# Features and exponentials in half tiles, a later norm of y, the quotient ahead of the residual, and Wq in quadrants

**Profile.** How to read it: one execution, slowest core, us unless ns; L and a number is a source line. 1 busy time by engine, 2 the same in 40 slices (tenths; PEclk the granted TensorE clock), 3 DMA queues, 4 the chain that set the end, 5 groups by cost and what they waited for, 6 DMA issues and landing times.

```text
span 3073.0 us, 54223 instructions; the slowest of 8 cores (3032.2 to 3073.0 us)
## 1 busy us (share of the span) xinstructions
PE 2733.5 (89%) x17982; PEld 1520.4 (49%) x18310; DVE 1532.7 (50%) x3099; ACT 1141.6 (37%) x1542; POOL 548.7 (18%) x300
## 2 busy tenths in 40 slices
PE   1899999978888888873399999999969999999999
PEld 1566666656666666641144444444424444444444
DVE  3656565545565555553265544555644333333333
ACT  1566666655555555551144444444410000000000
POOL 1111111003444443442000000000121211112211
PEclk9999999999999999996699999999989999999999
DMA  9655555355767667659633444334774544555443
GB/s 185 166 131 131 131 134 143 104 108 151 199 186 197 182 182 195 171 160 129 117 100 101 117 114 114 102 105 110 152 177 165 178 165 164 177 185 177 173 165 123
DMA packets 346000, 458.49 MB, mean 149 GB/s; under 512 B 209772, under 2 KB 275708, under 8 KB 333444
## 3 DMA queue, kind: packets, MB, share of 16 engines
q1 hardware_dynamic: 327284, 395.47, 47.0%
q0 software_dynamic: 9232, 25.97, 5.2%
q10 hardware_dynamic: 9216, 33.56, 2.7%
HBM read 249.69 MB, written 180.36 MB: 140 GB/s over the span
## 4 chain that ended last, share of the span: by engine, by line
PE 77%; DVE 6%; issue 5%; ACT 5%; SPq 4%; DMA 2%; DVEq 0%; ACTq 0%; POOL 0%; POOLq 0%
PE pc L1257 21%; PE pc L1219 20%; PE pc L1158 9%; PE pc L1150 5%; PE pc L1176 5%; ACT arena L487 4%; PE pa L1257 3%; PE pa L1219 3%; PE pf L1046 3%; SPq L391 3%; PE pf L1088 3%; DMA hscr<-arena 2%; PE pa L1108 1%; PE pa L1067 1%; DVE bnst L609 1%
## 5 line engine op out<-in xcount | busy, mean ns | idle before, releaser
L1219 PE MATMUL pc<-arena 128*128 128x512 bf16 x3010 | 684.6, 381 | 94.3 <-DVE arena L893 50.8
L1257 PE MATMUL pc<-arena 128*128 128x512 bf16 x3010 | 668.3, 381 | 21.2 <-DVE arena L937 12.6
L487 ACT ACTIVATE arena<-pf 128x1024 bf16<-128x1024 f32 x512 | 523.7, 1023 | 362.3 <-PE pf L1088 197.6
L1219 PEld LDWEIGHTS pc<-arena 128*128 128x128 bf16 x3072 | 300.5, 98 | 457.3 <-issue 98.0
L1158 PE MATMUL pc<-arena 128*128 128x256 bf16 x3584 | 436.8, 274 | 65.9 <-DVE arena L639 65.0
L1257 PEld LDWEIGHTS pc<-arena 128*128 128x128 bf16 x3072 | 300.8, 98 | 383.8 <-issue 23.5
L1158 PEld LDWEIGHTS pc<-arena 128*128 128x128 bf16 x3584 | 351.8, 98 | 137.3 <-issue 69.4
L998 DVE SCALAR_TENSOR_TENSOR arena<-pc,arena 128x512 f32<-128x512 f32 x192 | 132.8, 691 | 433.4 <-PE pc L1257 420.3
L917 DVE SCALAR_TENSOR_TENSOR arena<-pc,arena 128x512 bf16<-128x512 f32 x256 | 176.8, 691 | 275.2 <-ACT arena L576 157.5
L1382 POOL TENSOR_TENSOR arena<-arena,ctxT 128x1024 f32<-128x1024 f32 x64 | 150.8, 2376 | 611.3 <-DMA arena<-x1scr 611.3
L1176 PE MATMUL pc<-arena 128*128 128x512 bf16 x934 | 231.0, 379 | 6.0 <-DMA arena<-arena 1.3
(11 more groups left out here) (110 smaller groups left out, 2577.3 us busy)
## 6 DMA issues: line engine op xcount, KB each, us to landing
arena<-x SPq DMA_DIRECT2D x64, 1024.0 KB, 7.3
hscr<-arena SPq DMA_DIRECT2D x128, 512.0 KB, 2.9
arena<-hscr SPq DMA_DIRECT2D x64, 1024.0 KB, 5.6
x1scr<-arena SPq DMA_DIRECT2D x32, 1024.0 KB, 4.3
arena<-x1scr SPq DMA_DIRECT2D x32, 1024.0 KB, 9.3
out<-arena ACTq DMA_DIRECT2D x64, 512.0 KB, 4.4
xqscr<-arena SPq DMA_DIRECT2D x16, 1792.0 KB, 8.8
arena<-xqscr SPq DMA_DIRECT2D x16, 1792.0 KB, 11.3
```

What stands on the lines that cost most here:

```text
L487: act.activation(qk[f % 4], PF[:, :], AF.Exp).then_inc(s_exp, 1)
L1219: i_m = pe.matmul(bank, wt[:, dc, :], mv[:, dc, :], start=(first and dc == 0), stop=(dc == 3), skip_group_check=True)
L1257: i_m = pe.matmul(bank, wt[:, i, :], mv[:, i, :], start=(first and i == 0), stop=(i == 15), skip_group_check=True)
```

**Timings so far.**

| | before |
|---|---|
| time, median of 3 runs | 3075.02 us (3073.74 to 3080.13) |
| profiled execution, its own time | 3074.6 us |
| its span, slowest core | 3073.0 us |
| spans of the 8 cores | 3032.2 to 3073.0 us |
| TensorE busy | 2733.5 us (89%) |
| VectorE busy | 1532.7 us (50%) |
| ScalarE busy | 1141.6 us (37%) |
| GpSimd busy | 548.7 us (18%) |
| 150 to 400 us (K and V): TensorE, VectorE, ScalarE busy | 240.8, 151.0, 167.3 of 250 us |
| 900 to 1,100 us (Q, attention, output projection): the same | 175.7, 118.4, 114.0 of 200 us |
| one exponential (L487, 128x1024), ScalarE | 1,023 ns |
| one residual (L765, 128x512), VectorE | 691 ns |
| one copy of a projection (L494, 128x512), ScalarE | 592 to 595 ns |

**Task.**

```python
# layer 1: linear attention with exponential features, H=16 heads of 64, F=256 features
h = layernorm(x)
q, k, v = h @ Wq + bq, h @ Wk + bk, h @ Wv + bv          # each (8192, 16, 64)
q_prime = exp(einsum('bnhd,df->bnhf', q, wq_feat))
k_prime = exp(einsum('bnhd,df->bnhf', k, wk_feat))
D_inv = 1 / (einsum('bnhf,bhf->bnh', q_prime, k_prime.sum(axis=1)) + 1e-6)
context = einsum('bnhf,bnhd->bhfd', k_prime, v)
x = x + einsum('bnhf,bhfd,bnh->bnhd', q_prime, context, D_inv).reshape(b, n, 1024) @ Wproj + bproj
# layer 2: top-1 expert of 8, chosen once for each sequence
y = layernorm(x)
e = argmax(y.mean(axis=1) @ Wr + br)
x = x + relu(y @ W1[e] + b1[e]) @ W2[e] + b2[e]
```

**Change tried.** Each step now has 16 half parts k. A tile of features is made, exponentiated and counted in two halves of 512 columns, one bank of PF each; features wait for the exponential two halves back, and context and attention still run for a whole tile, at odd k. The plan tables place the projection groups by half parts, and the output projection's pieces are cut in two by `PLAN_P`. y's rstd comes at k = 1 in place of i = 0, and its norm in four calls of 512 columns (k = 4, 5, 8, 9) in place of two of 1,024. On VectorE the quotient stands ahead of the residual, residuals stand in parts 0, 2, 5 and 6, and the statistics of the new x come ahead of the projection's chain. Wq is loaded in four quadrants, each once its part of Wk has been used, and its combinations are spread over four parts; the first two groups wait for the load alone. The diff, without the counts that only follow from the halves and without `feat_q`, which is halved like `feat_k`:

```diff
@@ -267,15 +267,21 @@
-    PLAN_A = [[(0, 1), (1, 1)], [(0, 2), (1, 2)], [(0, 6), (1, 6)], [(0, 5)],
-              [(1, 5), (0, 7)], [(1, 7), (0, 4)], [(1, 4), (0, 3)], [(1, 3)]]
-    PLAN_B = [[], [(0, 1), (0, 2)], [], [(0, 6), (0, 5)], [], [(0, 7)], [], [(0, 4), (0, 3)]]
+    PLAN_A = [[(0, 1)], [(1, 1)], [(0, 2)], [(1, 2)], [(0, 6)], [(1, 6)], [(0, 5)], [],
+              [(1, 5)], [(0, 7)], [(1, 7)], [(0, 4)], [(1, 4)], [(0, 3)], [(1, 3)], []]
+    PLAN_B = [[], [], [(0, 1)], [(0, 2)], [], [], [(0, 6)], [(0, 5)],
+              [], [], [(0, 7)], [], [], [], [(0, 4)], [(0, 3)]]
+    PLAN_P = [(0, 0, 4), (0, 4, 8), None, None, (1, 0, 4), (1, 4, 8), None, None,
+              (2, 0, 4), (2, 4, 6), None, (2, 6, 8), (3, 0, 4), (3, 4, 8), None, None]
     T_END = 2 * NG + NH + 4
-    def plan(T, i):
+    def plan(T, k):
         if T < 2 * NG:
-            return PLAN_A[i]
-        return PLAN_B[i] if T < 2 * NG + NH else []
+            return PLAN_A[k]
+        return PLAN_B[k] if T < 2 * NG + NH else []
     def unit_kind(T):
...
@@ -475,16 +481,27 @@
         def apply(L, src, t):
             act.wait_ge(s_nm, L + 1)
             act.activation(xn_block(L, t), src[:, t * D:(t + 1) * D]
-                           .rearrange("p (dc k) -> p dc k", k=128) if L < NH
-                           else src[:, t * D:(t + 1) * D],
+                           .rearrange("p (dc k) -> p dc k", k=128),
                            AF.Identity, bias=nmr[L % 2][:, t:t + 1],
                            scale=rstd[L % 2][:, t:t + 1]).then_inc(s_ap[L % 2], 1)
-        def exp(f):
-            act.wait_ge(s_ft, f + 1)
-            if f >= 4:
-                act.wait_ge(s_cx, f - 3)
-            act.activation(qk[f % 4], PF[:, :], AF.Exp).then_inc(s_exp, 1)
+        def apply_y(L, src, q):
+            t = q // 2
+            act.wait_ge(s_nm, L + 1)
+            i_y = act.activation(xn[L % 2][:, q * 512:q * 512 + 512],
+                                 src[:, q * 512:q * 512 + 512],
+                                 AF.Identity, bias=nmr[L % 2][:, t:t + 1],
+                                 scale=rstd[L % 2][:, t:t + 1])
+            if q % 2 == 1:
+                i_y.then_inc(s_ap[L % 2], 1)
+
+        def exp(hf):
+            f, h = hf // 2, hf % 2
+            act.wait_ge(s_ft, hf + 1)
+            if hf >= 8:
+                act.wait_ge(s_cx, hf - 7)
+            act.activation(qk[f % 4][:, h * 512:h * 512 + 512], PF[:, h * 512:h * 512 + 512],
+                           AF.Exp).then_inc(s_exp, 1)
         def snap_ab(T, b, n):
             if n == 1:
...
@@ -520,27 +537,27 @@
         ln_rstd(2)
         ln_rstd(3)
         for T in range(T_END + 1):
-            for i in range(8):
-                if T == 0 and i == 2:
+            for k in range(16):
+                if T == 0 and k == 4:
                     ln_rstd(4)
-                if T == 1 and i == 2:
+                if T == 1 and k == 4:
                     ln_rstd(5)
+                if 2 <= T < 2 * NG + 2 + NH:
+                    exp(16 * (T - 2) + k)
+                for b, n in plan(T, k):
+                    snap_ab(T, b, n)
                 if 37 <= T and T - 37 < NH:
                     L = NH + T - 37
-                    if i == 0:
+                    if k == 1:
                         ln_rstd(L)
-                    if i in (2, 4):
-                        if i == 2 and L >= NH + 2:
+                    if k in (4, 5, 8, 9):
+                        if k == 4 and L >= NH + 2:
                             act.wait_ge(s_yst[L % 2], 16 * ((L - NH) // 2))
                             act.wait_ge(s_ysum, 2 * (L - NH - 1))
-                        if i == 2 and L < NH + 2:
+                        if k == 4 and L < NH + 2:
                             act.wait_ge(s_tx[L % 2], 16 * (NH // 2))
-                        apply(L, xB[(L - NH) % 4], i // 2 - 1)
-                if 2 <= T < 2 * NG + 2 + NH:
-                    exp(8 * (T - 2) + i)
-                for b, n in plan(T, i):
-                    snap_ab(T, b, n)
-                if 2 <= T < NH - 4 and i == 4:
+                        apply_y(L, xB[(L - NH) % 4], k - 4 if k < 8 else k - 6)
+                if 2 <= T < NH - 4 and k == 9:
                     ln_rstd(T + 4)
         act.wait_ge(s_rdve, 5)
...
@@ -627,6 +644,23 @@
                 bn(u, xA[u % 3], q)
                 if q % 2 == 1:
                     aggr(u, q // 2)
+
+        c_wq = {}
+
+        def wcombine_q(step):
+            W = WA
+            if step == 0:
+                dve.wait_ge(s_wq, 64)
+                c_wq[0] = mark(dve.tensor_tensor(W["s3"], W["11"], W["21"], ALU.subtract))
+            elif step == 1:
+                dve.wait_ge(s_d, c_wq[0])
+                c_wq[1] = mark(dve.tensor_tensor(W["21"], W["21"], W["22"], ALU.add))
+            elif step == 2:
+                dve.wait_ge(s_d, c_wq[1])
+                c_wq[2] = mark(dve.tensor_tensor(W["s2"], W["21"], W["11"], ALU.subtract))
+            else:
+                dve.wait_ge(s_d, c_wq[2])
+                dve.tensor_tensor(W["s4"], W["12"], W["s2"], ALU.subtract).then_inc(s_wc, 1)
         def wcombine(W, s_in):
             dve.wait_ge(s_in, 16)
...
@@ -796,8 +830,12 @@
                     statsA(5, range(4))
                 if T == 1 and i == 3:
                     ln_nmr(5)
-                if T == 2 * NG and i == 1:
-                    wcombine(WA, s_wq)
+                if T == 2 * NG - 1 and i >= 6:
+                    wcombine_q(i - 6)
+                if T == 2 * NG and i == 0:
+                    dve.wait_ge(s_const, 16 * N_CONST)
+                if T == 2 * NG and i < 2:
+                    wcombine_q(i + 2)
                 if 2 <= T < NH - 4:
                     if i in (0, 1):
                         statsA(T + 4, [i])
@@ -811,15 +849,19 @@
                     xcombine(T // 2 + 1, i - 2)
                 if i == 1 and 37 <= T < 37 + NH:
                     ln_nmr(NH + T - 37)
-                for b, n in plan(T, i):
+                if proj and i in (3, 7):
+                    L = NH + u_p
+                    dve.wait_ge(s_res, 4 * u_p + (2 if i == 3 else 4))
+                    for q in ((0, 1) if i == 3 else (2, 3)):
+                        bn(L, xB[u_p % 4], q)
+                    aggr(L, 0 if i == 3 else 1)
+                for b, n in plan(T, 2 * i) + plan(T, 2 * i + 1):
                     if n in (2, 3, 4, 7):
                         if kind == "v":
                             chain_v(T, b, n)
                         else:
                             chain_kq(T, b, n)
                 if i % 2 == 0:
-                    if proj:
-                        residual(u_p, i // 2)
                     f = 8 * (T - 2) + i - 1
                     if 0 < f < FB:
                         context_add(f // 2)
@@ -827,12 +869,8 @@
                             context_final(f // 2 - 8 * (NG - 1))
                     elif FB < f < 2 * FB:
                         quotient((f - FB) // 2)
-                if proj and i in (3, 7):
-                    L = NH + u_p
-                    dve.wait_ge(s_res, 4 * u_p + (2 if i == 3 else 4))
-                    for q in ((0, 1) if i == 3 else (2, 3)):
-                        bn(L, xB[u_p % 4], q)
-                    aggr(L, 0 if i == 3 else 1)
+                if proj and i in (0, 2, 5, 6):
+                    residual(u_p, {0: 0, 2: 1, 5: 2, 6: 3}[i])
         c_pad = mark(dve.memset(prod8[0:8, 1024:1032], 0.0))
         dve.wait_ge(s_d, c_pad)
...
@@ -1031,66 +1069,66 @@
     def pe_prog(pe):
-        def feat_k(f):
+        def feat_k(hf):
+            f, tt = hf // 2, hf % 2
             g, p, half = f // 16, (f % 16) // 2, f % 2
-            if f % 16 == 0:
+            if hf % 32 == 0:
                 for b in range(2):
                     pe.wait_ge(s_c11[b], 2 * g + 1)
                     pe.wait_ge(s_c12[b], 2 * g + 1)
                     pe.wait_ge(s_c21[b], 2 * g + 1)
                     pe.wait_ge(s_c22[b], 2 * g + 1)
-            if f >= 1:
-                pe.wait_ge(s_exp, f)
-            for tt in range(2):
-                c = half * 256 + tt * 128
-                i_f = pe.matmul(PF[:, tt * 512:tt * 512 + 512], KT[g % 2][:, p, c:c + 128],
-                                wkf[:, :], start=True, stop=True)
-            i_f.then_inc(s_ft, 1)
-
-        def context(f):
+            if hf >= 2:
+                pe.wait_ge(s_exp, hf - 1)
+            c = half * 256 + tt * 128
+            pe.matmul(PF[:, tt * 512:tt * 512 + 512], KT[g % 2][:, p, c:c + 128],
+                      wkf[:, :], start=True, stop=True).then_inc(s_ft, 1)
+
+        def context(hf):
+            f, tt = hf // 2, hf % 2
             g, p, half = f // 16, (f % 16) // 2, f % 2
             P = f // 2
-            if f % 16 == 0:
+            if hf % 32 == 0:
                 for b in range(2):
                     pe.wait_ge(s_c11[b], 2 * g + 2)
                     pe.wait_ge(s_c12[b], 2 * g + 2)
```

(125 more changed lines are left out.)

**Effect.** Faster: a run takes 1.7% less time than it did.

The changed kernel took 3,024.32 us (median; lowest 3,020.49) against 3,075.02 us before: ratio 0.9834, 95% interval 0.9815 to 0.9852. Executions in which one die stood at a lower clock than the other are left out of every ratio and every trace, which leaves one execution of the last experiment's kernel, too few for a ratio; a median in microseconds is one of all executions. The profiled execution took 3,035.81 us, its slowest core (core 3) 3,034.2 us.

The account below looks back on a forecast made before the run. TensorE was taken to bound the attention stages, with only idle time ahead of its matmuls to win. -28 -4 -54 +29 -6 = -63 us gave 3,012 us, between 2,985 and 3,040 with 8 chances in 10.

Parts of the forecast that it names:

- K and V steps: From 80 to 760 us: halves remove 28 of 35 us of TensorE's exponential waits; Wq by quadrants, loaded earlier, gives -4.
- Q steps, exponentials: From 760 to 1,250 us: 24.3 us of exponential waits go; with the quotients' waits 41.5 us, -54 in 16 pairs.
- Q steps, quotients: From 760 to 1,250 us: 17.2 us go, the quotient no longer behind a 0.69 us residual; counted within the -54.
- The last chain operation ends 1.8 us later: Q steps: statistics before the chain and quotient before the residual delay every second step's first features, +29 us.
- The last steps, without projection groups: End of the attention stages: the quotient gains some 6 us there.
- The way to slower: VectorE's longer queue holds up every step by some 5 us; 32 steps give back 160, about 3,140 us; slower: 0.06.
- After the attention stages: Past about 1,380 us: the change was said to act only in the attention stages, with no term for the rest.

Follow-up runs that it names:

- the last experiment's kernel: Whole exponentials, y's early norm and statistics behind the projection's chain put back together in the changed kernel; no ratio, router's first matmul at 1,382.8 us (before: 1,392.2).

**Why the prediction came close and where it missed.**

The forecast was 3,012 us, 63 us less; measured were 3,024 us, 51 us less. The main cause of the gain is that TensorE's waits for exponentials and for quotients went away. The main reason that it is not larger is one reordering on VectorE: with the statistics of the new x put back behind the projection's chain, and nothing else, the router started 43 us earlier still and the kernel took 2,987.87 us (0.9696 of before, against 0.9834).

**K and V steps: 28 us for halved exponentials and 4 us for Wq.** Right, and the size came out, in part by luck. TensorE's first features of Q started 32.4 us earlier on core 3. With whole exponentials alone put back, 26 us of that were lost, and waits of 30.3 us for exponentials stood up to 760 us where the changed kernel has 7.1 us. But of the 35.4 us that the forecast read up to 760 us, 11.2 us are waits of the first Q steps. Up to the first Q features the listed waits on core 3 fell by 17.2 us for exponentials (21.1 to 3.9 us) and 4.3 us for Wq. For the other 11 us the record has only that TensorE's busy time for the same number of matmuls fell from 579.7 to 567.8 us; no listed wait explains it. The wait of 4.3 us for Wq's combination does not appear any more; Wq's part was not undone by itself.

**Q steps, exponentials: the 24.3 us go.** They went, to zero. (With the quotients' 17.2 us that is 41.5 us in 490 us. The forecast made it 3.4 us for a pair of Q steps and 54 us in 16 pairs; with pairs of 43.16 us it is 3.7 and 58 us.) The reason that the forecast gave, that the exponential stood behind y's rstd, which waited for VectorE's statistics, is borne out, but the change holds several remedies for it. With whole exponentials put back the waits were 0.5 us; with y's norm early again 3.0 us; with both 7.5 us; with both and the statistics behind the projection's chain 26.2 us. So in these steps the halves were not needed, and neither was the statistics' new place. The late norm of y is another matter: with it alone undone the router started 19 us later, not by waits but because the lower clock lasted longer.

**Q steps, quotients: the 17.2 us go.** They did, and this part was worth more than its listed waits: with the quotient behind the residual and the output projection in whole pieces at odd k, the router started 43 us later and the ratio was 0.9983. The forecast had priced it at about 22 us, the 17.2 us scaled to 16 pairs. Of the 3.0 us that a pair of steps then lost, 0.8 us are the clock, by the pairs without a drop (43.5 against 41.3 us). The waits listed explain 1.4 us: 0.8 us for the quotient and 1.1 us for attention's own exponential, which nothing in the trace before had shown, less 0.5 us at the chain; the rest stays unresolved. What the part is worth depends on the others: with whole exponentials, the early norm of y and the statistics behind the chain beside it, it saved only 1.1 us a pair, where no drop came.

**The last chain operation ends 1.8 us later, +29 us in 16 pairs.** The mechanism was right and so was the length of the wait: it went from 1.4 to 3.35 us, at every second step only. This is the term that was mis-sized, since the wait costs more than its own length. Behind 13 of the 14 such waits on core 3 TensorE's granted clock fell to its lower level (0.50, 1.2 GHz), at once or one group later, and four matmuls took 1.91 us in place of 1.03 us. Compared with the kernel with the statistics behind the chain, a pair of steps costs 3.1 us more, 1.7 us for the wait and 1.4 us for the clock. The changed kernel gives the same price by itself: pairs with no drop took 41.0 to 41.3 us, pairs with one about 42.6 us. In all that makes some 20 us on core 3. The forecast won 31 us in the Q steps (54 - 29 + 6); on core 3 only 15.3 us were won.

The Trainium skill describes under "TensorE: Matmul & The Clock Gate", section "HAM oscillation — how this bites in real kernels", a kernel in which a wait for DMA comes back in every tile and makes the engine throttle and start the next tile cold each time. The trace agrees in the main: the granted clock over 490 us was 0.96 with waits of 3.35 us and 1.00 with waits of 1.66 us. It was not each time, though: behind 16 of the 112 long waits on the eight cores no matmul was slow.

**The last steps, without projection groups: 6 us.** Too much: from the last wait for the chain to the router's first matmul it took 64.5 us before and 62.7 us after (medians of the cores), 1.8 us less.

**The way to slower, VectorE holding up every step.** It did not happen: in 490 us there were 12 waits for the chain, one for each pair, and no other.

**After the attention stages: nothing.** Right within what the cores scatter: the rest took 1,640 to 1,680 us before and 1,634 to 1,691 us after.

**What to carry to other kernels.**

When a change makes a wait on the bounding engine longer, look past the wait: here a wait of 3.35 us mostly cost 1.4 us more in matmuls at the lower clock, and one block moved on another engine was worth 43 us. Put what feeds the bounding engine first in a helper's queue, and side work such as statistics behind it, where its own reader has slack. And when several parts of a change cure one wait, undo them singly and together: of three cures for the waits for exponentials each could be undone alone with at most 3.0 us of them coming back, and one of the three was what cost the time.

**What the runs showed of the hardware.**

- TensorE's granted clock fell to 0.50 behind most waits of 3.35 us for the chain (changed kernel, 96 of 112 on eight cores), behind most of 2.8 to 2.9 us (quotient put back behind the residual: behind one of 2.92 us the next eight matmuls of the output projection took 3.48 us in place of 1.89 us) and behind some of 2.05 us (whole exponentials, early norm of y and late statistics together). It did not fall behind those of 1.66 us (late statistics alone). The kernel before had waits of up to 2.0 us in the same stretch at a clock of 1.00. So in these kernels equal waits went either way, from about 2 us up to 3.4 us.
- A pair of Q steps has few lengths, by how many groups ran at the lower level: 41.0 to 41.3, 42.3 to 42.9 or 43.9 to 44.0 us in the changed kernel. With y's norm put back alone most pairs on seven cores are of the longest kind (44.1 to 44.6 us; clock 0.93 over 490 us against 0.96), at waits of the same length. What makes it so stays open.
- Two exponentials of 128x512 took 595 ns each, 1,190 ns, where one of 128x1024 took 1,023 ns. ScalarE was busy for 74 us more in all, and TensorE did not feel it.
- In one execution of the changed kernel, TensorE's waits for the combination of the first expert weights, which are gathered by indirect DMA, had a longest of 18.1 us on core 7 and of 76.6 us on core 3. Those two are also the fastest and the slowest core of that execution (2,977.2 and 3,034.2 us). All eight cores gather at this time; what makes one late was not tested.
